# Second cross-attention of a gated two-layer block: values stationary, exponentials turned by VectorE and moved by transfers

### Which function is being tuned?

```python
def instance_norm(x):                       # over the 1024 positions
    mu = jnp.mean(x, axis=-1, keepdims=True)
    var = jnp.mean((x - mu) ** 2, axis=-1, keepdims=True)
    return (x - mu) * jax.lax.rsqrt(var + EPS)
qp = jnp.einsum('oc,bcn->bon', Wq, instance_norm(q)) + bq[None, :, None]
kp = jnp.einsum('oc,bcm->bom', Wk, instance_norm(k)) + bk[None, :, None]
sp = jnp.einsum('oc,bcm->bom', Ws, s) + bs_[None, :, None]
attn = jax.nn.softmax(jnp.einsum('bcn,bcm->bnm', qp, kp), axis=-1)
mean = jnp.einsum('bnm,bvm->bvn', attn, sp)
mean_sq = jnp.einsum('bnm,bvm->bvn', attn, sp * sp)
std = jnp.sqrt(jax.nn.relu(mean_sq - mean * mean))
cs = instance_norm(c) * std + mean
# q is _layernorm(x); k, c and s are ctx; then x = x + tanh(g_xattn[1]) * cs
```

### Which lines change?

The work goes by pairs of query tiles (256 positions), 64 pairs in all, in one unrolled list of steps. Values and squared values are now the stationary operand and the turned exponentials (256 columns) move, so mean and mean square come out as channels by positions and need no turning. The exponentials are turned within 32 x 32 blocks by VectorE, in place, and four transfers of 256 KB a pair move the blocks to where they belong; keys are laid out in a permuted order for it. ScalarE takes the heads and GpSimd the tails from the landed copy. The row sums come from the exponential's accumulation; their reciprocals go to DRAM and come back spread over all partitions. The normalizations of q and k are folded into scaled weights (one scaling and one shift a sequence), and ctx is loaded a second time for the modulation. Scores run three pairs ahead of the weighing. Two waits of the ffn stages follow the new layout; the low-rank operand of the last ffn lands elsewhere, and its weights are loaded when the last pairs are under way.

```diff
-    VW = 2 * P + 2
+    PAIR = 2 * P
+    LAST = 4 * NB - 1
...
+        p_tile, pt_tile = [P, 4, 2, PAIR], [P, 2, 4, PAIR]
+        p = [over(nc, "x_p0", p_tile, F32, env["stage_at"] + 24 * N), sb("p1", p_tile)]
+        pt_h = [sb(f"pt_h{i}", pt_tile, F32R) for i in range(2)]
+        pt_l = [sb(f"pt_l{i}", pt_tile, F32R) for i in range(2)]
+        pt_land = [over(nc, f"x_pt_land{i}", pt_tile, F32, nc.sbuf_base - 8 * N * (2 - i)) for i in range(2)]
+        pt_l.append(over(nc, "x_pt_l2", pt_tile, F32R, env["lora_b_at"]))
+        pt_land.append(over(nc, "x_pt_land2", pt_tile, F32, env["lora_b_at"]))
+        kn_f, std = sb("kn_f", [P, N]), sb("std", [P, N])
+        ms, rcp_all = sb("ms", [P, 2, 2, PAIR]), sb("rcp_all", [P, 2, PAIR])
+        smax, row_sum, rcp = sb("smax", [P, NT]), sb("row_sum", [P, 2, NT]), sb("rcp", [P, 2, NT])
...
+        permuted = lambda slot: flat(slot[:]).rearrange("p (k j a) -> p a k j", a=4, j=32)
+        as_permuted = lambda t: t.rearrange("p (a k j) -> p a k j", a=4, j=32)
+        by_tile = lambda ap: ap.rearrange("p (t n) -> p t n", t=2)
+        by_row = lambda ap: ap.rearrange("p (n t) -> p t n", t=2)
+        steps = [(h, h // 4, h % 4) for h in range(-3, LAST + 1)]
+        inside = lambda b: 0 <= b < NB
...
+            def move(h):
+
+                sp.wait_ge(S["p_blocks"], 2 * h + 2)
+                if h >= 3:
+                    sp.wait_ge(S["pv_mm"], h - 2)
+                for g in range(4):
+                    sp.dma_start(pt_land[h % 3][:, :, g],
+                                 p[h % 2][32 * g:32 * g + 32].rearrange("p a t n -> p (a t n)")).then_inc(
+                        landed[h % 2], 16)
+
+            def write_sums(h):
+
+                sp.wait_ge(S["p_rec"], h + 1)
+                t = 2 * (h % 4)
+                sp.dma_start(env["sums"][h % 4].rearrange("(p t) -> p t", t=2),
+                             rcp[:, h // 4 % 2, t:t + 2]).then_inc(written[h % 4], 16)
+
+            def spread_sums(h):
+
+                sp.wait_ge(written[h % 4], 16 * (h // 4 + 1))
+                if h >= 2:
+                    sp.wait_ge(S["sq_out"], h - 1)
+                sp.dma_start(rcp_all[:, h % 2], env["sums"][h % 4].unsqueeze(0).broadcast_to([P, PAIR])).then_inc(
+                    spread[h % 2], 16)
...
+            for h, b, i in steps:
+                if 0 <= h + 2 <= LAST:
+                    move(h + 2)
+                if h >= 0:
+                    spread_sums(h)
+                if h + 3 <= LAST:
+                    write_sums(h + 3)
+                if i == 2 and 2 <= b + 2 < NB:
+                    load_ctx(b + 2)
+                if i == 3 and 1 <= b < NB:
+                    load_ctx_again(b)
+                if h == LAST - 3:
+                    sp.wait_ge(S["s_mm"], 2 * LAST + 2)
+                    load_lora(sp, env, 1, b_land[:])
+                if h == LAST - 2:
+                    sp.wait_ge(S["sp_mm"], NB)
+                    sp.wait_ge(S["q_mm"], NB)
+                    sp.wait_ge(S["k_mm"], NB)
+                    sp.wait_ge(landed[0], 64 * 2 * NB)
+                    load_w(sp, env, 1)
...
+            def tail_scores(h, t):
+                pool.wait_ge(S["pt_head"], 2 * h + t + 1)
+                pool.tensor_tensor(pt_l[h % 3][:, t], pt_land[h % 3][:, t], f32(pt_h[h % 2][:, t]),
+                                   ALU.subtract).then_inc(S["pt_tail"], 1)
...
-            def turn_scores(b, t):
-                wait(pe, S["p_exp"], 8 * b + t + 1)
-                turn(turn_ps, lambda i: p[:, t % 2, i * P:(i + 1) * P]).then_inc(S["p_turned"], 1)
...
+            def scores(h):
+                for n in range(2):
+                    t = 2 * h + n
+                    if t >= 2:
+                        pe.wait_ge(S["p_exp"], t - 1)
+                    rows = slice(t % 8 * P, (t % 8 + 1) * P)
+                    for a in range(2):
+                        mm = three_pass(pe, work_ps[n][:, a], pair(qp, ALL, rows),
+                                        pair(kp, ALL, slice(512 * a, 512 * a + 512)))
+                    mm.then_inc(S["s_mm"], 1)
+
+            def weigh(h, tiles=range(NT)):
+
+                (vh, vl), ph, pl = v[h // 4 % 2], pt_h[h % 2], pt_l[h % 3]
+                moving = lambda t, k: t[:].rearrange("p t g (k i) -> p (t g) k i", i=32)[:, :, k, :]
                 if tiles[0] == 0:
+                    if h % 4 == 0:
+                        pe.wait_ge(S["v_tail"], h // 2 + 2)
+                    pe.wait_ge(S["pt_tail"], 2 * h + 2)
+                    if h >= 2:
+                        pe.wait_ge(S["x_mean"], h - 1)
+                        pe.wait_ge(S["sq_out"], h - 1)
+                        pe.wait_ge(S["mean2"], h - 1)
+                for k in tiles:
+                    for e in range(2):
+                        out = acc_ps[:, h % 2, PAIR * e:PAIR * e + PAIR]
+                        for n, (w, x) in enumerate(((vh, ph), (vh, pl), (vl, ph))):
+                            mm = pe.matmul(out, w[:, k, e, :], moving(x, k), start=k == 0 and e == 0 and n == 0,
+                                           stop=k == NT - 1 and e == 1 and n == 2)
...
+            pe.wait_ge(S["k_tail"], 1)
+            for h, b, i in steps:
+                if h + 3 <= LAST:
+                    if i == 1 and inside(b + 1):
+                        pe.wait_ge(S["q_tail"], b + 2)
+                        pe.wait_ge(S["k_tail"], b + 2)
+                    scores(h + 3)
+                if h == -3:
+                    pe.wait_ge(S["sc_moved"], 2)
+                    shifts()
+                if i == 0 and inside(b + 1):
+                    pe.wait_ge(S["sp_done"], b + 1)
+                    if b == 0:
+                        pe.wait_ge(S["shift_done"], 2)
+                    pe.wait_ge(S["xq_tail"], b + 2)
+                    pe.wait_ge(S["w_tail"], b + 1)
+                    project_scaled(0, xq, "q_mm")
+                    weigh(h, range(NT // 2))
+                    pe.wait_ge(S["q_tail"], b + 2)
+                    pe.wait_ge(S["c_tail"], b + 2)
+                    project_scaled(1, ch, "k_mm")
+                    weigh(h, range(NT // 2, NT))
+                    continue
+                if i == 1 and 1 <= b + 1 < NB:
+                    project_values(pe, env, turn_ps, ch, S["sp_mm"])
+                if h == LAST:
+                    lora_turn_b(pe, lora, [turn_ps], ident)
+                if h >= 0:
+                    weigh(h)
...
+            def scale_weights(b):
+
+                act.wait_ge(S["k_mm"], b)
+                for n in range(2):
+                    act.activation(w_scaled[:, n], w_turned[:, n], ACT.Copy, scale=sc[:, n, b:b + 1]).then_inc(
+                        S["w_done"], 1)
+                act.wait_ge(S["w_done"], 2 * b)
+                act.activation(wk[0][:], w_scaled[:], ACT.Copy).then_inc(S["w_head"], 1)
...
+            def exp(h, t):
+                act.wait_ge(S["s_max"], 2 * h + t + 1)
+                if h >= 2:
+                    act.wait_ge(landed[h % 2], 64 * (h // 2))
+                n = 2 * (h % 4) + t
+                act.activation(p[h % 2][:, :, t], flat(work_ps[t][:]).rearrange("p (a x) -> p a x", a=4), ACT.Exp,
+                               bias=smax[:, n:n + 1], accum_out=row_sum[:, h // 4 % 2, n:n + 1]).then_inc(S["p_exp"], 1)
+
+            def head_scores(h, t):
+                act.wait_ge(landed[h % 2], 64 * (h // 2 + 1))
+                if h >= 2:
+                    act.wait_ge(S["pv_mm"], h - 1)
+                act.activation(pt_h[h % 2][:, t], pt_land[h % 3][:, t], ACT.Copy).then_inc(S["pt_head"], 1)
+
+            def square_mean(h):
+                act.wait_ge(S["x_mean"], h + 1)
+                if h >= 2:
+                    act.wait_ge(S["var"], h - 1)
+                act.activation(ms[:, h % 2, 0], acc_ps[:, h % 2, 0:PAIR], ACT.Square).then_inc(S["mean2"], 1)
...
+            def turn_blocks(h, t):
+
+                dve.wait_ge(S["p_exp"], 2 * h + t + 1)
+                dve.transpose(p[h % 2][:, :, t], p[h % 2][:, :, t]).then_inc(S["p_blocks"], 1)
+
+            def invert_sums(h):
+                n = 2 * (h % 4)
+                dve.reciprocal(rcp[:, h // 4 % 2, n:n + 2], row_sum[:, h // 4 % 2, n:n + 2]).then_inc(S["p_rec"], 1)
+
+            def divide(h):
+
+                dve.wait_ge(S["pv_mm"], h + 1)
+                dve.wait_ge(spread[h % 2], 16 * (h // 2 + 1))
+                means, squares = acc_ps[:, h % 2, 0:PAIR], acc_ps[:, h % 2, PAIR:2 * PAIR]
+                dve.tensor_tensor(by_tile(means), by_tile(means), by_row(rcp_all[:, h % 2]),
+                                  ALU.mult).then_inc(S["mean_out"], 1)
+                if h >= 2:
+                    dve.wait_ge(S["var"], h - 1)
+                dve.tensor_tensor(by_tile(ms[:, h % 2, 1]), by_tile(squares), by_row(rcp_all[:, h % 2]),
+                                  ALU.mult).then_inc(S["sq_out"], 1)
+
+            def add_mean(h):
+
```

(153 more changed lines are left out.)

356 lines of the change are left out of this document (105 added, 251 removed).

### Where does the old version spend its time?

How to read it: one execution, slowest core, us unless ns; L and a number is a source line. 1 busy time by engine, 2 the same in 40 slices (tenths; PEclk the granted TensorE clock), 3 DMA queues, 4 the chain that set the end, 5 groups by cost and what they waited for, 6 DMA issues and landing times. The chain is left out here.

```text
span 1857.4 us, 29499 instructions
## 1 busy us (share of the span) xinstructions
PE 1789.8 (96%) x11303; PEld 1572.0 (85%) x11303; DVE 1410.2 (76%) x1797; ACT 873.6 (47%) x969; POOL 531.0 (29%) x258
## 2 busy tenths in 40 slices
PE   5999999999999799998999999999999999999999
PEld 4788888888788677887999999999999999987887
DVE  5789989999898747775677778777777777776553
ACT  4665665556566420102555555555555555541010
POOL 2343334333433300002233333333333333220000
PEclk9999999999999999999999999999999999999999
DMA  7000000000000202210000000000000000302332
GB/s 279 12 12 11 11 23 11 11 11 23 11 11 13 91 23 57 45 45 12 24 12 12 11 11 11 11 11 11 8 4 11 11 11 11 114 12 74 96 90 79
DMA packets 33561, 62.79 MB, mean 34 GB/s; under 512 B 4464, under 2 KB 22000, under 8 KB 33520
## 3 DMA queue, kind: packets, MB, share of 16 engines
q1 hardware_dynamic: 33520, 62.23, 10.6%
HBM read 39.15 MB, written 8.39 MB: 26 GB/s over the span
## 5 line engine op out<-in xcount | busy, mean ns | idle before, releaser
L39 PE MATMUL acc<-x_v_h,x_pt_h 128*128 128x258 f32 x1024 | 298.0, 291 | 0.0
L41 PE MATMUL acc<-x_v_h,x_pt_l 128*128 128x258 f32 x1024 | 289.0, 282 | 0.0
L40 PE MATMUL acc<-x_v_l,x_pt_h 128*128 128x258 f32 x1024 | 288.9, 282 | 0.0
L1384 ACT ACTIVATE x_pt_h<-turn 128x1024 fp32r<-128x1024 f32 x128 | 131.4, 1027 | 233.5 <-PE turn L1240 233.5
L40 PEld LDWEIGHTS acc<-x_v_l,x_pt_h 128*128 128x128 f32 x1024 | 194.3, 190 | 2.0
L39 PEld LDWEIGHTS acc<-x_v_h,x_pt_h 128*128 128x128 f32 x1024 | 193.5, 189 | 2.0
L41 PEld LDWEIGHTS acc<-x_v_h,x_pt_l 128*128 128x128 f32 x1024 | 193.5, 189 | 0.0
L1378 ACT ACTIVATE x_p<-work,x_smax 128x1024 f32<-128x1024 f32 x128 | 142.5, 1113 | 97.4 <-DVE x_smax L1467 97.3
L1472 DVE TENSOR_TENSOR x_pt_l<-turn,x_pt_h 128x1024 fp32r<-128x1024 f32 x128 | 156.0, 1219 | 41.9 <-ACT x_pt_h L1384 41.9
L297 POOL TENSOR_TENSOR a_qs<-a_qs,a_qrec 128x1024 f32<-128x1024 f32 x64 | 121.9, 1904 | 226.7 <-DVE a_qrec L556 226.7
L1467 DVE TENSOR_REDUCE x_smax<-work 128x1 f32<-128x1024 f32 x128 | 156.2, 1220 | 26.2 <-PE work L41 24.2
(11 more groups left out here) (258 smaller groups left out, 4537.0 us busy)
## 6 DMA issues: line engine op xcount, KB each, us to landing
stage<-in_ctx SPq DMA_DIRECT2D x32, 512.0 KB, 3.3
f_lands<-f_blocks SPq DMA_DIRECT2D x112, 128.0 KB, 2.7
X<-in_x SPq DMA_DIRECT2D x16, 512.0 KB, 10.7
w_rows<-in_L_ffn_W SPq DMA_DIRECT2D x16, 512.0 KB, 6.9
out<-X SPq DMA_DIRECT2D x16, 512.0 KB, 2.6
lora_a<-in_L_ffn_A SPq DMA_DIRECT2D x1, 1024.0 KB, 16.2
f_gbias<-in_L_ffn_bias SPq DMA_DIRECT2D x2, 512.0 KB, 3.6
lora_b<-in_L_ffn_lora_B SPq DMA_DIRECT2D x1, 512.0 KB, 4.2
```

The source lines that it names most:

```text
L39: eng.matmul(out, lh, rh, start=first, stop=False)
L40: eng.matmul(out, lh, rl, start=False, stop=False)
L41: return eng.matmul(out, ll, rh, start=False, stop=last)
L1384: act.activation(pt[t % 2][0][:].rearrange("p t n -> p (t n)"), flat(turn_ps[:]), ACT.Copy).then_inc(S["pt_head"], 1)
```

### How fast was the old version?

| before | |
|---|---|
| time | 1861.14 us (1859.48 to 1861.55) |
| the profiled execution | 1859.35 us, its span 1857.4 us |
| busy over the whole span | TensorE 96%, its weight load 85%, VectorE 76%, ScalarE 47%, GpSimd 29% |
| granted TensorE clock | 0.994 of full speed |
| second attention, first to last exponential started | 876.7 to 1638.2 us; 127 tiles, so 47.97 us for 8 |
| row maximum of 128 x 1024 (VectorE) | 1220 ns |
| subtraction of the turned head (VectorE) | 1218 ns |
| exponential (ScalarE) | 1113 ns |
| head of the turned exponentials (ScalarE) | 1027 ns |
| normalization to x_kn_f (VectorE), GpSimd at work | 2216 ns |
| normalization to f_xn (VectorE) in the last ffn, no GpSimd work | 804 ns |

### What was predicted before the run?

TensorE was taken to bound the second attention, with a floor of about 40 us a sequence: 1861 - 126 (turning) + 24 (stall) + 10 (pipeline fill) = 1769 us. Predicted 1768 us, likely between 1740 and 1835.

### What happened to the run time?

Faster: a run takes 3.4% less time than it did.

The kernel takes 1797.41 us after the change (median of 4 runs, 1795.4 to 1798.24), beside 1860.35 us before on the same chip: ratio 0.966, 95% interval 0.9643 to 0.9676, so 63 us faster.

A forecast was written before the change was run, and what follows sets the result against it.

The forecast's parts named there:

- the turning left TensorE: Second attention: TensorE sets the time, busy 379.92 of 380 us; without turning the exponentials its floor becomes about 40 us a sequence.
- The work taken off: TensorE in the second attention: eight plus two turnings of 0.79 us go, 7.9 us of 48 per sequence, 126 us in all.
- the stall: Once per sequence the projection slot waits for ScalarE and VectorE to clear it: 1.5 us a sequence, 24 us.
- hide the transfers: Second attention: scores made three pairs ahead were to cover the time of the transfers.
- The idle time at the ends: Filling the pipeline three pairs deep: about 6.5 us of VectorE a pair against 2.8 of TensorE, some 10 us more idle.
- a few: Loading the last weights later may cost a few us; the sum gives it no term of its own.
- The block transposes: VectorE, second attention: 2.0 us a tile in place of a 1.22 us subtraction; VectorE near 38.5 us a sequence.
- nearly level: Second attention, per sequence: TensorE about 40 us, VectorE near 38.5, GpSimd about 34, so three engines almost equally loaded.
- The forecast's way to the other side: GpSimd holds up VectorE's block transposes; at 1.5 times their length VectorE needs 46.5 us a sequence, kernel near 1875 us; slower: 0.10.
- GpSimd was sized right: GpSimd takes the subtractions at 2.4 us each, about 34 us a sequence in the second attention.

### Why was the prediction right, and which term was too small?

- **The main cause was forecast: the turning left TensorE, which set the time.** In the second attention TensorE was busy 380 of 380 us before. With only one of eight blocks turned, and the rest of each tile left unturned, the kernel before ran 58 us faster (1801.85 us); with 100 us of further matmuls put into the changed kernel it ran 43 us slower (1840.23 us), with TensorE never idle. So the time came from the work taken off TensorE. The change made a sequence 5.5 us shorter (48.5 to 43.0 us).
- **The work taken off was a little more than forecast.** The forecast was ten turnings of 0.79 us, 7.9 us a sequence. TensorE's own work in the changed kernel is 39.6 us a sequence (45.8 us with the further matmuls, less their 6.2), so it came to 48.5 - 39.6 = 8.9 us. The rows of before allow an explanation that no run tried: the first matmul behind a turning (at 1202.95 us) takes 0.32 us to the start of the next one, where the others take 0.23 us. With these 0.09 us a turning costs 0.88 us, and ten of them 8.8 us.

```profile
1202.95 0.48 PE L39 MATMUL work<-stage,x_wts_h 128*128 128x512 f32 x1
1203.27 0.39 PE L40 MATMUL work<-stage,x_wts_h 128*128 128x512 f32 x1
```

- **The term that was too small: the stall.** The prediction took "1.5 us of stall a sequence, 24 us". Measured are 2.3 us of idle TensorE and about 0.9 us for the 4% of the time at 1.2 instead of 2.4 GHz, 3.2 us a sequence, some 50 us in all. The clock's part was left out altogether: before the change TensorE was never idle there and the granted clock was 1.00; after it 0.98, and 1.00 again when further matmuls filled the idle time. In the changed kernel a stretch at 1.2 GHz follows the wait in seven of the fourteen sequences; a wait of 2.64 us before 1456.67 us had one behind it and a wait of 2.68 us before 1025.41 us had none. With one of eight blocks turned TensorE was idle 15.2 us in 380, no piece over 1.4 us, and the clock stayed at 1.00. By the Trainium skill, "TensorE: Matmul & The Clock Gate", Part 1, a block that watches how busy the array is sets this clock; the runs here agree, as the half-clock stretches vanish with the idle time.
- **The step of the stall was right, the wait mostly another.** The prediction had the projections wait for ScalarE and VectorE to clear their slot. The waits lie at the projections, but 28 of their 33 us (900 to 1560 us) stand before the projection of q, 22.2 us of them put down to GpSimd's tail of x; only 4.7 us are a wait for the slot before that of k. Yet the waits replace each other. With the tail of x on VectorE that wait was gone, TensorE waited 30.7 us before the k projection, and the time rose by 5 us. Reciprocals sent ahead of the moves made it 3 us more, the next ctx loaded one step earlier 3 us less, the heads of the next exponentials taken before the square root 34 us more. The earlier ctx and the tail of x on VectorE together won 8.5 us (1788.88 us); emptying the slot first on top of these took the wait before the k projection away and cost 31 us. Which order of the engines would free TensorE was not found. That the scores three pairs ahead "hide the transfers" held only in part: once per sequence VectorE waited up to 3.6 us for reciprocals and ScalarE up to 5.5 us for exponentials.
- **The idle time at the ends came near the 10 us forecast.** The weighing starts 17.4 us later (883.4 to 900.8 us), but five more tiles of scores are made ahead in that time (48 score matmuls instead of 18). TensorE's idle time from 860 us to the first weighing rose from 6.2 to 13.3 us, and behind the last weighing from 9.6 to 14.5 us: 12 us more in all, where the forecast had 10 and "a few". The forecast left out the clock here too: before the first weighing it is 0.79 on average, where it was 0.85.
- **The sum was right in part by errors that cancel.** The forecast was 126 us less work, 24 us of stall and 10 us at the ends, 92 us less. Estimated from the measured terms they are 16 x 8.9 = 142 us, 51 us and 12 us, 79 us less; 63 us were measured. The slower clock at the ends takes part of the 16 us between these two, and the rest was not assigned.
- **The block transposes were over-priced, without effect.** They were put at 2.0 us, as in the ffn, and took 1.23 us. VectorE is busy 30.5 us of a sequence (426.59 / 14) and not 38.5; it was not near the limit, so the three engines were not "nearly level". The forecast's way to the other side, transposes held up by GpSimd, did not come: their mean is 1229 ns while GpSimd is busy 81% of the time (487.66 of 602.30 us). Another operation of VectorE, the last addition to X with two operands in on-chip memory, took 1783 ns (1284 to 3228) against 1275 before; that GpSimd is the reason was not tried by itself. The Trainium skill, "SBUF — State Buffer", "SBUF: two separate sides", has a shared port pair as an exclusive lock between GpSimd and those VectorE operations that have two operands there or run in a two-port mode; both numbers agree with it.
- **GpSimd was sized right** (34 us a sequence forecast, 487.66 / 14 = 34.8 measured), but that TensorE would wait for it (22.2 us for its tail of x) was not forecast.

### What carries over to other kernels?

Work moved off a full engine gave back only part of its time here (5.5 of 8.9 us a sequence): when three engines come to 30 to 35 us of work beside 40 on the first, count the waits of the one step per round in which they all meet, and allow for a half clock behind idle TensorE time too. Taking away the wait that a profile shows, one at a time, told little here, since it came back at another place; filling the idle time with matmuls gave both the first engine's own work (39.6 us) and the size of the loss in one run.

### What did the runs show of the hardware?

- The block transpose of 128 x 1024 float32 took 2006 ns where it read every fourth element (16 bytes from one to the next) and 1229 ns here, in place with runs of 256 elements. The Trainium skill, "SBUF — State Buffer", "Door 1: The DMA port swizzle", says that consecutive accesses to one 16-byte line run at full bandwidth and that each one to a new line pays; the two numbers agree with that.
- The transfers: windows of the changed kernel without an engine's name (length in us, clock, DMA share, GB/s). On-chip moves reached 373 GB/s, and the window in which the load of ctx from DRAM for the modulation (issued at 1020.23 us) was under way shows fuller engines (shares over 1, as packets overlap) and 91 GB/s. The size of the load is not shown to be the reason: with that load cut to 64 of its 1024 columns (issued at 1023.05 us) the window from 1024 to 1026 us still shows 87 GB/s.

```profile
1018.00:1020.00 2.00, 1.00 1.07 373
...
1022.00:1024.00 2.00, 1.00 1.43 91
```

- The 256-column matmul with its moving operand in runs of 32 elements cost 0.12 us, the same as 258 columns in one run before.
